# Two attentions of a fused kernel: unit loops as run-time loops instead of written out, and the causal mask added by a matmul instead of cut out by GpSimd

## The chip, the cores and the metric

The kernel runs on one core of one Trainium2 chip, as one program of 2840 us. The metric is device microseconds of one execution, lower is better. The engines of the core run their own instruction streams and meet at semaphores: TensorE (PE; its weight loads have a row of their own, PEld), VectorE (DVE), ScalarE (ACT), GpSimd (POOL) and SyncE (SP), which here does nothing but issue DMAs. A "q" behind an engine's name marks its sequencer: register operations, branches and DMA issues.

## The reference

```python
# x (8, 512, 256), ctx (8, 1601, 256), 16 heads of 16
def _L0_xattn_ref(query, key, value, ...):
    q = (query @ Wq.T + bq).reshape(B, -1, HEADS, HEAD_DIM)
    k = (key @ Wk.T + bk).reshape(B, -1, HEADS, HEAD_DIM)
    v = (value @ Wv.T + bv).reshape(B, -1, HEADS, HEAD_DIM)
    attn = jax.nn.softmax(einsum('bqhd,bkhd->bhqk', q, k) * scale)
    return einsum('bhqk,bkhd->bqhd', attn, v).reshape(B, -1, DIM) @ Wo.T + bo
...
def _attention(x, wq, wk, wv, wo):      # self attention of the second layer
    ...                                 # q, k rotated (rope), 16 heads of 16
    causal = jnp.triu(jnp.ones((S, S), bool), k=1)
    scores = jnp.where(causal, -jnp.inf, scores)
    attn = jax.nn.softmax(scores, axis=-1)
    ...
h = x + _attention(_rmsnorm(x, g1), wq, wk, wv, wo)
y = h + _moe(_rmsnorm(h, g2), w_router, wg, wu, wd)      # 8 experts, top 2
...
x = x + _L0_xattn_ref(_layernorm(x), ctx_1024, ctx_1024, ...)
x = x + _L0_ffn_ref(_layernorm(x), ...)
```

## The kernel before, in words

The stages follow one another: `prepare_weights`, `project_inputs` (q, k and v of the cross attention; its middle is a run-time loop of 3 iterations, L216), the cross attention, `invert_denominators`, `project_self` (q, k and v of the self attention), the causal self attention, `finish_self`, `route` and `experts`. Both attentions are one function, called with kv = 1601 and `causal` false (names `att_cross_...`), then with kv = 512 and `causal` true (names `att_self_...`).

A unit is one batch and one group of 4 heads, so there are 8 × 4 = 32 units. Inside a unit the scores are computed twice:

- `maxima` (L663): scores with queries on the partitions, in pieces of 401 keys (64 pieces in a unit of the cross attention) or of 128 to 512 keys (16 pieces in the causal one), only for their maxima. DVE reduces each piece to a negated maximum (L744). In the causal attention a further matmul, L666, adds a mask (ident × `mask_q`) in PSUM. POOL splits the negated maxima of a unit into three bf16 parts (`split`, L790 to L794), PE turns them (L672), ACT copies them and sends them by DMA into rows of `q_pack`, so that the next scores come out with the maximum subtracted.
- `scores` (L682): transposed scores, keys on the partitions, in STEPS steps of a unit (13 key tiles × 4 heads = 52 in the cross attention, 4 × 4 = 16 in the causal one), into three PSUM banks. ACT takes the exponential of each (L840).
- `products` (L697): after every 4 steps, fp32 matmuls of the 4 heads' values against the exponentials. In the causal attention POOL cuts first (`cut_later`, L803): one affine_select per step sets to 0 what lies beyond the diagonal in the 128x128 block on it, and the products wait for `cut_done`. In the cross attention they wait for ACT's `exp_done`.

The pieces of `maxima` are of the next two units and are spread between the steps by the table `step_of`. SP loads the packs of q and k (L590, L593: 12 DMAs per unit, for the unit 3 later), the values (L601, and L605 for a last partial tile: 4 or 8 DMAs per unit) and sends the results out (L610). In the causal attention a unit of SP is: wait for `st_done`, 12 loads, wait for `pv_done`, 4 loads of values, wait for `o_read`, one store. POOL's queue also loads the experts' gate and up weights during the causal attention (`gate_up_beside`), one DMA per unit.

On each engine the units 1 to 28 stand in a Python loop (`for i in range(units // 4 - 1): for r in range(1, 5)`), thus every unit's instructions are written out in the program, with constants as semaphore values and DMA addresses. Unit 0 and the last 3 units stand outside of it.

Of the kernel before, what the change touches and what calls it, by code (L numbers as in the profile page):

```python
# [8 lines left out]
ALU = mybir.AluOpType  # L9
# [3 lines left out]
P = 128  # L13
# [4 lines left out]
GH = 4  # L18
GROUPS = HEADS // GH
GR = GH * HD  # L20
SEQ = 512
# [20 lines left out]
MROWS = SROWS + 3  # L42
# [27 lines left out]
def prepare_weights(nc, w, keep):  # L70

    with ExitStack() as stack:
# [12 lines left out]
        with nc.Block() as block:  # L85
# [50 lines left out]
            @block.vector  # L136
            def _(dve):
                nc.vector.memset(keep["ln_eps"][:, :], LN_EPS)
                nc.vector.memset(keep["rms_eps"][:, :], RMS_EPS)
                dve.wait_ge(raw_in, 16 * 4)  # L140
                nc.vector.tensor_copy(by_dim[:, :, :].rearrange("p c (i d h) -> p (c i) d h", d=HD, h=P // HD),
                                      raw["Wo"][:, :, :].rearrange("p c (i h d) -> p (c i) d h", d=HD, h=P // HD))\
                  .then_inc(by_dim_ready, 1)
                for k, n in enumerate(("WqT", "WkT", "WvT", "WoT")):
                    dve.wait_ge(turned_ready, k + 1)
                    if n in ("WqT", "WkT"):
                        nc.vector.tensor_copy(keep[n][:, :, :].rearrange("p c (d h) -> p c d h", d=HD),
                                              turned[k][:, :, :].rearrange("p c (h d) -> p c d h", d=HD))
                    else:
                        nc.vector.tensor_copy(keep[n][:, :, :], turned[k][:, :, :])  # L150
                dve.wait_ge(consts_in, 16)
                for n in ("ident", "mask_q", "before"):
                    last = nc.vector.tensor_copy(keep[n + "_b"][:, :], keep[n][:, :])
                last.then_inc(turned_kept, 1)
                dve.wait_ge(turned_kept, 1)
# [306 lines left out]
def attention(nc, q_parts, k_parts, v_rows, out_rows, kv, causal, keep, units, beside=None):  # L462
# [7 lines left out]
    STEPS = NT * GH  # L470
# [20 lines left out]
    with ExitStack() as stack:  # L491
# [17 lines left out]
        m_rows_in = p.sem("m_rows_in")  # L509
        st_done = p.sem("st_done")  # L510
        exp_done = p.sem("exp_done")
        cut_done = p.sem("cut_done")
        pv_done = p.sem("pv_done")
        s_done = p.sem("s_done")
        s_read = p.sem("s_read")
# [69 lines left out]
        with nc.Block() as block:  # L585
            @block.sync
            def _(sp):
# [46 lines left out]
                for r in range(VBUFS - 1):  # L634
                    load_v(Unit(0, r))
                unit(Unit(0, 0), units - 1, False)
                for i in range(units // 4 - 1):
                    for r in range(1, 5):
                        unit(Unit(i, r), 3)
                for r in range(1, 4):  # L640
# [6 lines left out]
            def _(pe):  # L647
# [28 lines left out]
                def scores(u, s):  # L676
                    t, j = s // GH, s % GH
                    rows = tiles[t][1]
                    q0 = t * P if causal else 0

                    pe.wait_ge(exp_done, u.n * STEPS + s - bank_age(s) + 4)
                    mm = nc.tensor.matmul(ps_st[bank_of_step[s]][0:rows, q0:SEQ], kp[u.buf][0:MROWS, j, t * P:t * P + rows],  # L682
                                          qp[u.buf][0:MROWS, j, q0:SEQ], start=True, stop=True)
                    mm.then_inc(st_done, 1)

                def products(u, t):
                    rows = tiles[t][1]
                    q0 = t * P if causal else 0
                    if t == 0:
                        pe.wait_ge(v_in[u.vbuf], u.loads(VBUFS) * VLOADS)  # L690
                        pe.wait_ge(o_read, u.n + 1)
                    if causal:
                        pe.wait_ge(cut_done, u.n * STEPS + (t + 1) * GH)
                    else:
                        pe.wait_ge(exp_done, u.n * STEPS + t * GH + GH - 1 + 4)
                    for j in range(GH):
                        nc.tensor.matmul(ps_o[j * VW:(j + 1) * VW, q0:SEQ],  # L697
                                         va[u.vbuf][0:rows, t, j, :],
                                         pr[0:rows, (u.odd * STEPS + t * GH + j) % RING, q0:SEQ],
                                         start=(t == 0), stop=(t == NT - 1)).then_inc(pv_done, 1)  # L700
# [17 lines left out]
                    maxima(*event[1:])  # L718
                pe.wait_ge(ones_set, BUFS + 2 * VBUFS + 1)
                unit(Unit(0, 0), units - 1, False)  # L720
                for i in range(units // 4 - 1):
                    for r in range(1, 5):
                        unit(Unit(i, r), 3)
                for r in range(1, 4):
# [4 lines left out]
            def _(dve):  # L729
# [21 lines left out]
                for event in before_all():  # L751
                    maxima(*event[1:])
                unit(Unit(0, 0), units - 1)
                for i in range(units // 4 - 1):
                    for r in range(1, 5):
                        unit(Unit(i, r), 3)
                for r in range(1, 4):
# [3 lines left out]
            def _(pool):  # L761
# [33 lines left out]
                      .then_inc(m_split, 1)  # L795

                def cut_later(u, s):
                    q0 = s // GH * P
                    pool.wait_ge(exp_done, u.n * STEPS + s + 4)  # L800
                    pool.sem_inc(pool_turn, 1)
                    diagonal = pr[:, (u.odd * STEPS + s) % RING, q0:q0 + P]
                    nc.gpsimd.affine_select(out=diagonal, in_=diagonal, pattern=[[1, P]], base=0, channel_multiplier=-1,  # L803
                                            compare_op=ALU.is_ge, fill=0.0).then_inc(cut_done, 1)

                def unit(u, after):
                    for s in range(STEPS):
                        cut_later(u, s)
                        if s == 0 and after >= 1:
                            split(u.next(1))  # L810
                    if beside:
                        beside[1](pool, u.i + u.r // 4, u.r % 4)

                if causal:
                    split(Unit(0, 0))
                    unit(Unit(0, 0), units - 1)
                    for i in range(units // 4 - 1):
                        for r in range(1, 5):
                            unit(Unit(i, r), 3)
                    for r in range(1, 4):  # L820
                        unit(Unit(units // 4 - 1, r), 3 - r)
                else:
                    for i in range(units // 4):
                        for r in range(4):
                            split(Unit(i, r))

            @block.scalar
            def _(act):
# [41 lines left out]
                copy_max(Unit(0, 0), False)  # L870
                send_max(Unit(0, 0))
                unit(Unit(0, 0), units - 1, False)
                for i in range(units // 4 - 1):
                    for r in range(1, 5):
                        unit(Unit(i, r), 3)
                for r in range(1, 4):
# [801 lines left out]
def experts(nc, hn_rows, sums, out, keep, tiles, tokens):  # L1678
# [5 lines left out]
    with ExitStack() as stack:  # L1684
# [56 lines left out]
        with nc.Block() as block:  # L1741
# [161 lines left out]
            def _(dve):  # L1903
# [36 lines left out]

CONSTANTS = (("ident", P), ("mask_q", P), ("before", P), ("cos_q", SEQ), ("sin_q", SEQ),
             ("cos_k", SEQ), ("sin_k", SEQ), ("iota_left", EXPERTS), ("iota_tile", 96), ("iota_count", 64), ("iota_lane", P),
             ("token", 32), ("spare_row", 1),
             ("lt8", EXPERTS * EXPERTS))
# [2 lines left out]
def shape_constants():  # L1949
# [9 lines left out]
    out = {  # L1959
        "ident": np.eye(P, dtype=np.float32),  # L1960
        "mask_q": later,
        "before": (i[:, None] < i[None, :]).astype(np.float32),
        "cos_q": cos * np.float32(SCALE), "sin_q": sin * np.float32(SCALE), "cos_k": cos, "sin_k": sin,
        "iota_left": np.tile(EXPERTS - e, (P, 1)),
# [30 lines left out]
def build(nc, a, out, batches=8):  # L1995
# [18 lines left out]
    with ExitStack() as stack:  # L2014
# [7 lines left out]
        for n, w in (("bq", KC), ("bk", KC), ("g1", KC), ("bv", DIM), ("bo", DIM), ("g2", DIM), ("ln_eps", 1),  # L2022
                     ("rms_eps", 1)):
            keep[n] = p.sb(f"keep_{n}", [P, w])
        for n in ("ident", "mask_q", "before"):
            keep[n + "_b"] = p.sb(f"keep_{n}_b", [P, P], BF16)
        keep["w_router"] = p.sb("keep_w_router", [P, KC, EXPERTS])
        prepare_weights(nc, a, keep)
# [42 lines left out]
```

## Time and profile before

| | before |
|---|---|
| time, median of 3 runs | 2840.01 us (2840.0 to 2841.16) |
| profiled execution, its time | 2840.01 us |
| its span | 2838.3 us |
| PE busy over the span | 2564.8 us, 90% |
| DVE busy | 1778.4 us, 63% |
| ACT busy | 1454.2 us, 51% |
| POOL busy | 737.4 us, 26% |
| DMA engines, mean busy share of 16 | q1 44.5%, q0 5.6%, q10 0.4% |
| instruction queues | q8 1.44 MB 0.2%, q14 0.79 MB 0.1% |

The span is from the first to the last record of the slowest core; the execution's time was 1.7 us more. PE's matmuls overlap, so what a matmul adds is read from the distance between two starts, not from its duration. The cross attention lies in 305 to 1495 us or so of the span and the causal one in 1729 to 2050.

### The profile page before, as it was taken

Reading aid. Unit: us, or ns where it says so; the run is one execution under the profiler, and the core shown is the slowest. Engines: PE = TensorE matmul, PEld = TensorE weight load, DVE = VectorE, ACT = ScalarE, POOL = GpSimd, SP = SyncE. Lnnn points to the kernel's source line nnn. Section 1 sums busy time; section 2 is a strip of 40 time slices with the busy share of each in tenths; the row PEclk is TensorE's granted clock in tenths of the full one; section 3 lists DMA queues with packets and bytes.
Section 4 is the critical chain, followed back from the end, with each engine's and each line's share of the span. In section 5 each row is a group of like instructions: output and inputs, shape, how many; then the busy total and the mean of one; then the engine's idle time right before and its main releaser. Section 6 shows DMA issues by size and latency. Waiting matters only on the chain. (4 is left out here: it accounts for less than half of the span.)

```text
span 2838.3 us, 47367 instructions
## 1 busy us (share of the span) xinstructions
PE 2564.8 (90%) x14174; PEld 1298.8 (46%) x14175; DVE 1778.4 (63%) x3809; ACT 1454.2 (51%) x2957; POOL 737.4 (26%) x1327
## 2 busy tenths in 40 slices
PE   6998699999999999999994885999784799999996
PEld 4665133333333333333331552444354577777774
DVE  4665688888888888888871775777445322222221
ACT  2333177777777777777774553777611122222221
POOL 2444300000000000000000564666533433333332
PEclk9999599999999999999998997999986999999998
DMA  6776935555555454555512766998675121111223
GB/s 201 225 228 188 115 37 63 66 66 66 66 66 65 59 62 59 64 60 62 66 20 77 228 221 115 167 163 160 128 225 156 21 33 30 33 31 31 33 31 78
DMA packets 494440, 274.39 MB, mean 97 GB/s; under 512 B 309248, under 2 KB 462736, under 8 KB 494064
## 3 DMA queue, kind: packets, MB, share of 16 engines
q1 hardware_dynamic: 472176, 239.77, 44.5%
q0 software_dynamic: 16192, 30.16, 5.6%
q10 hardware_dynamic: 5888, 2.24, 0.4%
q8 instruction: 88, 1.44, 0.2%
q14 instruction: 96, 0.79, 0.1%
HBM read 172.15 MB, written 103.31 MB: 97 GB/s over the span
## 5 line engine op out<-in xcount | busy, mean ns | idle before, releaser
L744 DVE TENSOR_REDUCE att_cross_neg_max<-att_cross_ps_s 128x1 f32<-128x401 f32 x2048 | 1027.2, 567 | 167.9 <-PE att_cross_ps_s L663 165.5
L840 ACT ACTIVATE att_cross_probs<-att_cross_ps_st 128x512 f32<-128x512 f32 (+1 forms) x1664 | 879.5, 601 | 288.5 <-PE att_cross_ps_st L682 276.3
L663 PE MATMUL att_cross_ps_s<-att_cross_k_pack,att_cross_q_pack 96*128 96x401 bf16 x2048 | 655.7, 343 | 29.2 <-DMA att_cross_q_pack<-q_parts 28.7
L682 PE MATMUL att_cross_ps_st<-att_cross_q_pack,att_cross_k_pack 99*128 99x512 bf16 (+1 forms) x1664 | 630.2, 382 | 6.5 <-ACT att_cross_probs L840 5.0
L697 PE MATMUL att_cross_ps_o<-att_cross_probs,att_cross_v_tiles 128*32 128x512 f32 (+1 forms) x3328 | 443.0, 604 | 0.1
L663 PEld LDWEIGHTS att_cross_ps_s<-att_cross_k_pack,att_cross_q_pack 96*128 96x128 bf16 x2048 | 201.0, 98 | 389.5 <-DVE att_cross_neg_max L744 242.9
L682 PEld LDWEIGHTS att_cross_ps_st<-att_cross_q_pack,att_cross_k_pack 99*128 99x128 bf16 (+1 forms) x1664 | 163.7, 99 | 303.4 <-ACT att_cross_probs L840 192.0
L790 POOL CAST att_cross_neg_max_parts<-att_cross_neg_max_merged 128x16 bf16<-128x16 f32 x32 | 6.3, 197 | 1131.9 <-DVE att_cross_neg_max_merged L737 1131.9
L744 DVE TENSOR_REDUCE att_self_neg_max<-att_self_ps_s 128x1 f32<-128x128 f32 (+3 forms) x512 | 222.8, 485 | 100.9 <-PE att_self_ps_s L666 97.7
L840 ACT ACTIVATE att_self_probs<-att_self_ps_st 128x256 f32<-128x256 f32 (+3 forms) x512 | 201.6, 437 | 89.5 <-PE att_self_ps_st L682 80.9
L1921 DVE COPY moe_hiddenT<-moe_ps_h 128x256 f32<-128x256 f32 x142 | 60.3, 424 | 297.0 <-PE moe_ps_h L1824 297.0
L1878 ACT ACTIVATE moe_silu<-moe_ps_g 128x352 f32<-128x352 f32 x142 | 65.9, 464 | 300.9 <-PE moe_ps_u L1816 300.9
L1834 PE MATMUL moe_ps_y<-top_wd_sb,moe_hiddenT 128*128 (+1 forms) x852 | 196.0, 379 | 1.1 <-DVE moe_hiddenT L1922 1.1
L663 PE MATMUL att_self_ps_s<-att_self_k_pack,att_self_q_pack 96*128 96x128 bf16 (+3 forms) x512 | 152.6, 308 | 47.5 <-DMA att_self_q_pack<-q_parts 47.1
L1816 PE MATMUL moe_ps_g<-top_wg_sb,moe_rowsT 128*128 x568 | 192.8, 462 | 0.0
L1816 PE MATMUL moe_ps_u<-top_wu_sb,moe_rowsT 128*128 x568 | 192.1, 461 | 0.0
L1776 POOL DMA_INDIRECT sums<-moe_y,moe_target x71 | 113.4, 1598 | 280.4 <-ACT moe_y L1884 135.9
L1834 PEld LDWEIGHTS moe_ps_y<-top_wd_sb,moe_hiddenT 128*128 128x128 f32 (+1 forms) x852 | 161.6, 190 | 35.1 <-issue 1.4
L803 POOL TENSOR_SCALAR_AFFINE_SELECT att_self_probs<-att_self_probs 128x128 f32<-128x128 f32 x512 | 144.7, 292 | 106.9 <-ACT att_self_probs L840 97.1
L1915 DVE TENSOR_TENSOR moe_hidden<-moe_ps_u,moe_silu 128x352 f32<-128x352 f32 x142 | 73.5, 517 | 133.1 <-ACT moe_silu L1878 133.1
L682 PE MATMUL att_self_ps_st<-att_self_q_pack,att_self_k_pack 99*128 99x256 bf16 (+3 forms) x512 | 148.8, 303 | 3.8 <-ACT att_self_probs L840 1.8
L1816 PEld LDWEIGHTS moe_ps_u<-top_wu_sb,moe_rowsT 128*128 128x128 f32 x568 | 108.5, 191 | 60.7 <-issue 1.0
(220 smaller groups left out, 2865.4 us busy)
## 6 DMA issues: line engine op xcount, KB each, us to landing
att_cross_k_pack<-k_parts SPq DMA_DIRECT2D x192, 200.1 KB, 7.6
k_parts<-in_part SPq DMA_DIRECT2D x72, 256.0 KB, 3.3
in_rows<-in_ctx_dram SPq DMA_DIRECT2D x24, 512.0 KB, 4.4
v_rows<-in_v_biased SPq DMA_DIRECT2D x24, 512.0 KB, 2.9
att_cross_q_pack<-q_parts SPq DMA_DIRECT2D x192, 64.0 KB, 8.1
att_cross_v_tiles<-v_rows SPq DMA_DIRECT2D x128, 96.0 KB
att_self_k_pack<-k_parts SPq DMA_DIRECT2D x192, 64.0 KB, 3.7
att_self_q_pack<-q_parts SPq DMA_DIRECT2D x192, 64.0 KB, 3.7
```

Of the source, the lines that this page charges most:

```text
L663: mm = nc.tensor.matmul(ps_s[bank][:, 0:w], qp[v.buf][0:SROWS, j, q * P:(q + 1) * P], kp[v.buf][0:SROWS, j, s:s + w], start=True, stop=not ...
L682: mm = nc.tensor.matmul(ps_st[bank_of_step[s]][0:rows, q0:SEQ], kp[u.buf][0:MROWS, j, t * P:t * P + rows], qp[u.buf][0:MROWS, j, q0:SEQ], ...
L697: nc.tensor.matmul(ps_o[j * VW:(j + 1) * VW, q0:SEQ], va[u.vbuf][0:rows, t, j, :], pr[0:rows, (u.odd * STEPS + t * GH + j) % RING, q0:SEQ] ...
L744: nc.vector.tensor_reduce(nmax[v.odd][:, j * QT + q, i:i + 1], ps_s[bank][:, 0:w], AX.X, ALU.max, negate=True).then_inc(s_read, 1)
L803: nc.gpsimd.affine_select(out=diagonal, in_=diagonal, pattern=[[1, P]], base=0, channel_multiplier=-1, compare_op=ALU.is_ge, fill=0.0).the ...
L840: nc.scalar.activation(pr[0:rows, (u.odd * STEPS + s) % RING, q0:SEQ], ps_st[bank_of_step[s]][0:rows, q0:SEQ], ACT.Exp).then_inc(exp_done, 1)
L1776: pool.indirect_dma_start(out=sums, in_=y[t.par][:, :], in_offset=None, compute_op=ALU.add, out_offset=bass.IndirectOffsetOnAxis(ap=target ...
L1816: last = nc.tensor.matmul(ps[half][:, 0:HHALF], xT[t.par][:, i, :], wt[:, bass.ds(at, HHALF)], start=(i == 0), stop=(i == KC - 1))
L1834: last = nc.tensor.matmul(ps_y[:, :], hT[half][0:CW[c], c, :], wd[0:CW[c], bass.ds(at, DIM)], start=(half == 0 and c == 0), stop=(half == ...
L1878: nc.scalar.activation(sil[half][:, :], ps_g[half][:, 0:HHALF], ACT.Silu).then_inc(sil_ready, 1)
L1915: nc.vector.tensor_tensor(h[half][:, :], ps_u[half][:, 0:HHALF], sil[half][:, :], ALU.mult)\
L1921: nc.vector.tensor_copy(hT[half][:, 0:CH - 1, :], ps_h[half][:, 0:CH - 1, :])
```

## The change

It has three parts.

1. On SP, PE, DVE and ACT of both attentions the Python loop over i becomes a run-time loop, `Fori(0, units // 4 - 1)`: 7 iterations of 4 units, 6 branches back. POOL gets a run-time loop of 8 iterations over all its units. Semaphore values and DMA addresses inside the loops depend on the loop's register.
2. The diagonal blocks of the causal attention's transposed scores get their mask in PSUM, by a second matmul (ident × `mask_kv`, 128x128, bf16) behind each of `scores`; `cut_later` and `cut_done` go, and the products wait for `exp_done`. POOL is left with `split` and the weight DMA.
3. The constant `mask_kv` is added: 128 more columns (64 KB) in the constants' DMA and one more copy to bf16.

In the built program the loop bodies (4 units) of the cross attention have 2255 instructions on PE (weight loads and register operations counted), 522 on DVE, 654 on ACT and about 240 on SP; of the causal attention 895, 130, 222 and about 180. The body of project_inputs' loop, in both kernels, has 683 on PE. In the cross attention's body on PE 487 of the 2255 are register operations, waits or branches.

```diff
-                for n in ("ident", "mask_q", "before"):
+                for n in ("ident", "mask_q", "mask_kv", "before"):
                     last = nc.vector.tensor_copy(keep[n + "_b"][:, :], keep[n][:, :])
...
                     unit(Unit(0, 0), units - 1, False)
-                for i in range(units // 4 - 1):
+                with sp.Fori(0, units // 4 - 1) as i:       # likewise on PE, DVE and ACT
                     for r in range(1, 5):
                         unit(Unit(i, r), 3)
...
                     mm = nc.tensor.matmul(ps_st[bank_of_step[s]][0:rows, q0:SEQ], kp[u.buf][0:MROWS, j, t * P:t * P + rows],
-                                          qp[u.buf][0:MROWS, j, q0:SEQ], start=True, stop=True)
+                                          qp[u.buf][0:MROWS, j, q0:SEQ], start=True, stop=not causal)
+                    if causal:
+                        mm = nc.tensor.matmul(ps_st[bank_of_step[s]][0:rows, q0:q0 + P], keep["ident_b"][:, :],
+                                              keep["mask_kv_b"][:, :], start=False, stop=True)
                     mm.then_inc(st_done, 1)
...
-                    if causal:
-                        pe.wait_ge(cut_done, u.n * STEPS + (t + 1) * GH)
-                    else:
-                        pe.wait_ge(exp_done, u.n * STEPS + t * GH + GH - 1 + 4)
+                    pe.wait_ge(exp_done, u.n * STEPS + t * GH + GH - 1 + 4)
...
-                def cut_later(u, s):
...
-                if causal:
-                    split(Unit(0, 0))
-                    unit(Unit(0, 0), units - 1)
...
+                with pool.Fori(0, units // 4) as i:
+                    for r in range(4):
+                        split(Unit(i, r))
+                        if beside:
+                            beside[1](pool, i, r)
...
-CONSTANTS = (("ident", P), ("mask_q", P), ("before", P), ...
+CONSTANTS = (("ident", P), ("mask_q", P), ("mask_kv", P), ("before", P), ...
+        "mask_kv": np.ascontiguousarray(later.T),
```

On PE in the cross attention, before:

```order
L682 MATMUL att_cross_ps_st<-att_cross_q_pack,att_cross_k_pack 128x512 [waits att_cross_exp_done]
L663 MATMUL att_cross_ps_s<-att_cross_k_pack,att_cross_q_pack 128x401 [waits att_cross_s_read]
L697 MATMUL att_cross_ps_o<-att_cross_probs,att_cross_v_tiles 32x512 [waits att_cross_exp_done]
L697 MATMUL att_cross_ps_o<-att_cross_probs,att_cross_v_tiles 32x512 x3
L682 MATMUL att_cross_ps_st<-att_cross_q_pack,att_cross_k_pack 128x512 [waits att_cross_exp_done]
L663 MATMUL att_cross_ps_s<-att_cross_k_pack,att_cross_q_pack 128x401 [waits att_cross_s_read] x2
```

and after, at the same place of a unit (line numbers are one or two less: L663 is now L662, L682 is L681 and L697 is L696):

```order
L680 REGISTER_ALU
L681 MATMUL att_cross_ps_st<-att_cross_q_pack,att_cross_k_pack 128x512 [waits att_cross_exp_done]
L661 REGISTER_ALU
L662 MATMUL att_cross_ps_s<-att_cross_k_pack,att_cross_q_pack 128x401 [waits att_cross_s_read]
L696 MATMUL att_cross_ps_o<-att_cross_probs,att_cross_v_tiles 32x512 [waits att_cross_exp_done]
L696 MATMUL att_cross_ps_o<-att_cross_probs,att_cross_v_tiles 32x512 x3
L661 REGISTER_ALU
L662 MATMUL att_cross_ps_s<-att_cross_k_pack,att_cross_q_pack 128x401 [waits att_cross_s_read]
L680 REGISTER_ALU
L681 MATMUL att_cross_ps_st<-att_cross_q_pack,att_cross_k_pack 128x512 [waits att_cross_exp_done]
```

The matmuls stand in the same order; a register operation stands ahead of each that waits for a value inside the loop, save the products here, whose value is the one of a neighbour.

On PE in the causal attention, before:

```order
L682 MATMUL att_self_ps_st<-att_self_q_pack,att_self_k_pack 128x256 [waits att_self_exp_done]
L663 MATMUL att_self_ps_s<-att_self_k_pack,att_self_q_pack 128x384 [waits att_self_s_read]
L666 MATMUL att_self_ps_s<-top_keep_mask_q_b,top_keep_ident_b 128x128
L697 MATMUL att_self_ps_o<-att_self_probs,att_self_v_tiles 32x384 [waits att_self_cut_done]
L697 MATMUL att_self_ps_o<-att_self_probs,att_self_v_tiles 32x384 x3
L682 MATMUL att_self_ps_st<-att_self_q_pack,att_self_k_pack 128x128 [waits att_self_exp_done]
```

and after:

```order
L680 REGISTER_ALU
L681 MATMUL att_self_ps_st<-att_self_q_pack,att_self_k_pack 128x256 [waits att_self_exp_done]
L684 MATMUL att_self_ps_st<-top_keep_mask_kv_b,top_keep_ident_b 128x128
L661 REGISTER_ALU
L662 MATMUL att_self_ps_s<-att_self_k_pack,att_self_q_pack 128x384 [waits att_self_s_read]
L665 MATMUL att_self_ps_s<-top_keep_mask_q_b,top_keep_ident_b 128x128
L696 MATMUL att_self_ps_o<-att_self_probs,att_self_v_tiles 32x384 [waits att_self_exp_done]
L696 MATMUL att_self_ps_o<-att_self_probs,att_self_v_tiles 32x384 x3
L680 REGISTER_ALU
L681 MATMUL att_self_ps_st<-att_self_q_pack,att_self_k_pack 128x128 [waits att_self_exp_done]
L684 MATMUL att_self_ps_st<-top_keep_mask_kv_b,top_keep_ident_b 128x128
```

Each step has one more matmul (L684) between the scores and the next piece, and the products wait for ACT instead of POOL.

On SP in the causal attention, before, the end of one unit and the start of the next:

```order
L590 DMA att_self_k_pack<-k_parts 16x4x512
L593 DMA att_self_q_pack<-q_parts 16x4x512
L601 DMA att_self_v_tiles<-v_rows 128x4x16 [waits att_self_pv_done]
L601 DMA att_self_v_tiles<-v_rows 128x4x16 x3
L610 DMA out_rows<-att_self_out_buf 128x512 [waits att_self_o_read]
L590 DMA att_self_k_pack<-k_parts 16x4x512 [waits att_self_st_done]
L593 DMA att_self_q_pack<-q_parts 16x4x512
```

and after, the last loads of a unit and its store:

```order
L589 DMA att_self_k_pack<-k_parts 16x4x512
L592 DMA att_self_q_pack<-q_parts 16x4x512
L589 DMA att_self_k_pack<-k_parts 16x4x512
L592 DMA att_self_q_pack<-q_parts 16x4x512
L600 ISA [waits att_self_pv_done]
L600 DMA att_self_v_tiles<-v_rows 128x4x16
L600 ISA
L600 DMA att_self_v_tiles<-v_rows 128x4x16
...
L600 ISA
L600 DMA att_self_v_tiles<-v_rows 128x4x16
L608 REGISTER_ALU
L609 ISA [waits att_self_o_read]
L609 DMA out_rows<-att_self_out_buf 128x512
```

An ISA row is a fused operation on registers that forms an address; each DMA whose address comes from a register also takes a MOVE at run time, as in project_inputs' loop. The waits are at the same places.

## Rows read from the trace of the kernel before

**Rows 1.** Busy time of each engine in two windows: cross, then causal attention.

```profile
core 0: us, PE busy (x) PEld busy (x) DVE busy (x) ACT busy (x) POOL busy (x), PEclk, DMA share, GB/s
305.00:1495.00 1190.00, 1185.35 (x6928) 392.03 (x6932) 1031.67 (x2080) 869.44 (x1683) 35.08 (x135) 0.98 0.51 61
1729.00:2050.00 321.00, 291.34 (x2592) 135.70 (x2592) 222.83 (x512) 219.94 (x577) 187.89 (x672) 0.99 0.83 152
```

**Rows 2.** Timeline of PE in the cross attention: start, duration, instruction.

```profile
1014.63 0.34 PE L663 MATMUL att_cross_ps_s<-att_cross_k_pack,att_cross_q_pack 96*128 96x401 bf16 x1
1014.80 0.38 PE L682 MATMUL att_cross_ps_st<-att_cross_q_pack,att_cross_k_pack 99*128 99x512 bf16 x1
1015.02 0.51 PE L663 MATMUL att_cross_ps_s<-att_cross_k_pack,att_cross_q_pack 96*128 96x401 bf16 x2
...
1015.67 1.06 PE L697 MATMUL att_cross_ps_o<-att_cross_probs,att_cross_v_tiles 128*32 128x512 f32 x8
1016.67 0.34 PE L663 MATMUL att_cross_ps_s<-att_cross_k_pack,att_cross_q_pack 96*128 96x401 bf16 x1
```

**Rows 3.** Source line L672, one per unit: min/median/max ns, first and last start.

```profile
L672 PE MATMUL att_cross_ps_s<-top_keep_ident_b,att_cross_neg_max_parts x32: 217/219/289, 339.1 to 1483.0; 128*128 128x128 bf16 x32
...
L672 PE MATMUL att_self_ps_s<-top_keep_ident_b,att_self_neg_max_parts x32: 216/221/222, 1737.8 to 2036.0; 128*128 128x128 bf16 x32
```

**Rows 4.** PE's waits in 1745:2030: what it waited for: us, times, longest.

```profile
PE att_self_ps_s L663 <- DMA att_self_q_pack<-q_parts: 19.3, 23, 2.0
```

**Rows 5.** Timeline of SP's queue in the causal attention.

```profile
1889.38 0.43 SPq L590 DMA_DIRECT2D att_self_k_pack<-k_parts  x1
1889.85 0.43 SPq L593 DMA_DIRECT2D att_self_q_pack<-q_parts  x1
...
1895.73 3.37 SPq L601 DMA_DIRECT2D att_self_v_tiles<-v_rows  x4
1899.14 0.51 SPq L610 DMA_DIRECT2D out_rows<-att_self_out_buf  x1
1899.69 0.43 SPq L590 DMA_DIRECT2D att_self_k_pack<-k_parts  x1
```

**Rows 6.** Source line L216, the loop of project_inputs.

```profile
L216 PEldq ALU_OP  x3: 32/32/32, 84.1 to 210.3; - x3
L216 PEldq COMPARE_BRANCH  x3: 83/220/226, 84.2 to 210.4; - x3
...
L216 DVEq ALU_OP  x3: 40/40/40, 90.8 to 217.0; - x3
```

**Rows 7.** DMA queues in 85:230: packets, MB, share of 16 engines.

```profile
q8 instruction: 1, 0.02, 0.1%
```

**Rows 8.** DMA queues in 360:1440.

```profile
q8 instruction: 51, 0.84, 0.4%
```

**Rows 9.** Source line L590, loads of k: their issue, and to landing.

```profile
L590 SPq DMA_DIRECT2D att_self_k_pack<-k_parts x192: 311/427/2257, 1720.6 to 2021.2; - x192
...
DMA to landing us min/median/max: 2.3/4.4/25.9
```

**Rows 10.** Timeline of PE in the causal attention.

```profile
1892.07 0.22 PE L666 MATMUL att_self_ps_s<-top_keep_mask_q_b,top_keep_ident_b 128*128 128x128 bf16 x1
1892.13 0.33 PE L682 MATMUL att_self_ps_st<-att_self_q_pack,att_self_k_pack 99*128 99x384 bf16 x1
```

**Rows 11.** Source line L320, register work of stores inside project_inputs' loop.

```profile
L320 SPq FUSED_REGOPS  x90: 37/37/42, 40.1 to 222.8; - x90
L320 SPq MOVE k_parts<-in_part x72: 29/29/29, 40.1 to 215.3; - x72
```

**Rows 12.** Source line L803: its row, and who waited for it (us, times).

```profile
L803 POOL TENSOR_SCALAR_AFFINE_SELECT att_self_probs<-att_self_probs x512: 282/292/297, 1744.8 to 2049.0; 128x128 f32<-128x128 f32 x171
...
  PEld att_self_ps_o L697: 8.8, 39
  PE att_self_ps_o L697: 0.3, 1
```

More of the change, by code:

```diff
@@ L511, in attention @@
         exp_done = p.sem("exp_done")
-        cut_done = p.sem("cut_done")
         pv_done = p.sem("pv_done")
@@ L720, in _ @@
                 unit(Unit(0, 0), units - 1, False)
-                for i in range(units // 4 - 1):
+                with pe.Fori(0, units // 4 - 1) as i:
                     for r in range(1, 5):
@@ L753, in _ @@
                 unit(Unit(0, 0), units - 1)
-                for i in range(units // 4 - 1):
+                with dve.Fori(0, units // 4 - 1) as i:
                     for r in range(1, 5):
@@ L795, in split @@
                       .then_inc(m_split, 1)
-                def cut_later(u, s):
[L799 to L812, printed above, removed]
-                if causal:
-                    split(Unit(0, 0))
-                    unit(Unit(0, 0), units - 1)
[L817 to L825, printed above, removed]
+                with pool.Fori(0, units // 4) as i:
[3 more added lines that the diff above has]
+                            beside[1](pool, i, r)
+                if beside and beside[2]:
+                    beside[2](pool)
             @block.scalar
@@ L872, in _ @@
                 unit(Unit(0, 0), units - 1, False)
-                for i in range(units // 4 - 1):
+                with act.Fori(0, units // 4 - 1) as i:
                     for r in range(1, 5):
@@ L1939, in experts @@
         p.clear()
-CONSTANTS = (("ident", P), ("mask_q", P), ("before", P), ("cos_q", SEQ), ("sin_q", SEQ),
+CONSTANTS = (("ident", P), ("mask_q", P), ("mask_kv", P), ("before", P), ("cos_q", SEQ), ("sin_q", SEQ),
              ("cos_k", SEQ), ("sin_k", SEQ), ("iota_left", EXPERTS), ("iota_tile", 96), ("iota_count", 64), ("iota_lane", P),
@@ L2024, in build @@
             keep[n] = p.sb(f"keep_{n}", [P, w])
-        for n in ("ident", "mask_q", "before"):
+        for n in ("ident", "mask_q", "mask_kv", "before"):
             keep[n + "_b"] = p.sb(f"keep_{n}_b", [P, P], BF16)
```

## The prediction

> **What bounds the kernel now.** I read the busy time by windows first, because the change touches two stages only. In the cross attention PE is busy for 1185.35 of 1190 us and DVE for 1031.67 [rows 1]; the timeline shows why that is a real bound. Matmuls start back to back: a piece takes 0.17 us (1014.63 to 1014.80), a step's scores 0.22 (to 1015.02), a group of products 1.00 (1015.67 to 1016.67) [rows 2]. The transposes of the maxima, one per unit, start from 339.1 to 1483.0, so 31 periods give 36.9 us per unit [rows 3]. Whatever stops PE there is added to the time.
>
> In the causal attention PE is busy for 291 of 321 us, no other engine comes above 223, but the DMA engines are at 0.83 [rows 1]. 31 periods of 1737.8 to 2036.0 give 9.62 us per unit [rows 3]. PE waited for the q load 19.3 us in the 285 of 1745:2030 [rows 4], that is 0.65 per unit of 29.6 units. So PE alone would need 8.97 or less. What it waits for is SP's queue, which never rests: twelve loads at 0.47 us (1889.38 to 1889.85), four of values in 3.41 (1895.73 to 1899.14), a store in 0.55 (to 1899.69) make 9.6 [rows 5], which is the period. Two chains of nearly one length, then, SP's 9.6 ahead of PE's 8.97.
>
> **The change part by part.** The profiled execution took 2840.01 us at a span of 2838.3, and the median is the same 2840.01; the sum is made against that.
>
> *Register operations on PE in the cross attention.* A body of 4 units has 487 sequencer operations, 122 per unit; one such ALU_OP takes 32 ns [rows 6]. All exposed they would be 122 × 0.032 = 3.9 us per unit, 109 in the loop's 28 units. I take 0: the nearest rows are the branch and ALU_OP of project_inputs, and behind them stand matmuls of 0.17 to 0.22 us each [rows 2], during which the sequencer has room for 32 ns more. On DVE 64 reduces per unit take 32.2 us (1031.67 / 32) and 64 × 0.040 = 2.6 more [rows 6] stay under 36.9. Range 0 to 109.
>
> *Branches back in the cross attention.* Six of them. Those of project_inputs on PE took 0.08 to 0.23 us [rows 6], but its body of 683 instructions was on chip: the instruction queue moved one block of 0.02 MB in that window [rows 7]. In the cross attention it moved 51 blocks in 1080 us, every block once, without a gap on PE [rows 8]. After the change PE's body is 2255 instructions, more than three times the one that stayed. If the target must be fetched, PE stands for a transfer's way: a DMA took 2.3 us at least and 4.4 at the median from issue to landing [rows 9]. With 4.4: 6 × 4.4 = 26. If all stays on chip, 6 × 0.22 = 1.3. If DVE (522) and ACT (654) miss as well, each at another moment, 3 × 26 = 79; DVE has only 4.7 us per unit to catch up. I take 26, since the buffers of PSUM between the engines are few but the three branches lie close together.
>
> [...]
>
> *The mask matmul in the causal attention.* 16 per unit. The same matmul exists in the other half (L666): from its start at 1892.07 to the next at 1892.13 is 0.06 us [rows 10], 16 × 0.058 = 0.93. PE's chain becomes 8.97 + 0.93 = 9.90 us per unit.
>
> *SP in the causal attention.* Each DMA now takes a MOVE, 29 ns, and most a fused operation, 37 [rows 11]: 66 ns. The loads of q and k took 427 ns at the median and 311 at the least [rows 9], so some 115 ns of each is standing at a full queue, and the 66 can go there; for the 5 DMAs of values and results I count them, 5 × 0.066 = 0.3. SP's chain becomes 9.9 as well. At most 17 × 0.066 and a little for waits, 1.4; at least 0.
>
> With both chains at 9.9 the waits of either for the other no longer vanish behind one that is clearly longer. Before, PE's own irregularity cost nothing; I add 0.2 (an estimate, a third of the 0.65 that it waited). Period 10.1, 0.48 more than 9.62, over 31 periods 15 us. The lower end is PE's 9.90 alone, 0.28 × 31 = 9. The upper is SP's 9.6 + 1.4 = 11.0, 1.4 × 31 = 43.
>
> *The cut that goes.* POOL's 512 affine_selects took 292 ns each, and PE waited for them 0.3 us in all, its weight loads 8.8 [rows 12]. Removing them gives 0 to 9; I take 0, since those waits were beside a PE that had time. What POOL leaves of room is worth nothing: the DMA of weights on its queue is the same.
>
> *The rest.* Six branches of the causal loops at 0.22: 1.3. The constant: 64 KB more at 152 GB/s [rows 1] is 0.4 us and a copy on DVE about 0.2: 0.6.
>
> Sum: 0 + 26 + 15 + 0 + 1.3 + 0.6 = 43, so 2840 + 43 = **2883 us**.
>
> **The rivals.**
>
> *A, code stays on chip.* The cross branches cost 1.3 instead of 26. For it: the looped body of project_inputs ran from one fetch [rows 7]; against it: the body now is 3.3 times as long, and no row shows one of that size. Time: 2840 + 1.3 + 15 + 1.3 + 0.6 = 2858.
>
> *B, the register operations do show in the cross attention.* PE's sequencer must not only issue, it must be ahead; after a wait it has a register operation between it and the next matmul. If half of the 3.9 us per unit came out, 2 × 28 = 56: 2883 + 56 = 2939. Against it: pieces and steps each leave 0.17 us.
>
> *C, SP's register work is fully exposed.* Causal period 11.0: 43 instead of 15, with the branches 26: 2840 + 26 + 43 + 2 = 2911.
>
> *D, on the other side: the causal unit stays SP's and the code stays on chip.* Of PE's 8.97 some is waiting for ACT and DVE, in which a mask matmul costs nothing; if half a microsecond of the 0.93 falls there, PE stays at 9.4, under SP's 9.6, and if SP's 66 ns go into its queue's standing time, nothing is longer than before. Then 2840 + 1.3 + 1.3 + 0.6 = 2843, and up to 9 less if the weight loads' waits on POOL count, 2834. It decides where PE's gain in length stays under 0.65 per unit; for it speaks the full DMA at 0.83, against it the clean 0.06 of each added matmul and the branches.
>
> **How the numbers follow.** Forecast 0.52, A 0.2, B 0.1, C 0.08, D 0.1. The range: the forecast's own lies between the least fetch, 6 × 2.3 = 14 with 9 in the causal attention, 2865, and the three engines' misses, 2883 + 53 = 2936, of which I take the lower half, 2865 to 2910. To hold 8 in 10 it has to reach A at 2858 less its own causal spread of 6, and C at 2911: 2850 to 2920. B and D are left out. About 0.2%, 5.7 us, is what a measurement of this kernel can tell from no change: faster by more needs D's lower end, 0.04; within it D's upper end, 0.07; slower 0.89.
>
> **What would show it.** In the profile after, L671 in the cross attention should stay 36.9 apart inside an iteration, with a gap on PE of 2 to 5 us every fourth unit (right for the fetch, A if it is below 0.3), and the instruction queue should move about as many blocks again as before in the stage, not few. Register operations should leave the 0.17 and 0.22 steps as they are; B is right if they are 0.2 and 0.25. In the causal attention the added matmul, L684, should add 0.06 each, the period be near 10.1, and PE's wait for the q load fall from 0.65 to about 0.2 per unit; a period of 11 with a growing wait for q is C, one of 9.6 is D. I am wrong altogether if PE waits in the cross attention for DVE or ACT in every unit, or if a stage that neither loop touches moves by more than 1 us.

## The result, and the profile after

The changed kernel takes 2910.6 us (2909.8 to 2915.4) against 2840.6: ratio 1.0249, 95% interval 1.0231 to 1.0267, 70 us slower. The forecast was 2883, with a range of 2850 to 2920: slower was right, by 43 where it was 70. The profiled execution took 2918.7 us, 8 more than that median, with a span of 2916.9, 78.6 more than before; its stages divide the 78.6. Source line L671 of the changed kernel, which answers to [rows 3]:

```profile
L671 PE MATMUL att_cross_ps_s<-top_keep_ident_b,att_cross_neg_max_parts x32: 216/219/286, 342.3 to 1545.9; 128*128 128x128 bf16 x32
...
L671 PE MATMUL att_self_ps_s<-top_keep_ident_b,att_self_neg_max_parts x32: 216/216/311, 1801.9 to 2113.8; 128*128 128x128 bf16 x32
```

Cross attention: 1203.6 us from first to last instead of 1143.9, 59.7 more. Causal: 311.9 instead of 298.2, 13.7 more, a period of 10.06 (forecast: 10.1). All else together: 5.2, of it 3.2 ahead of the first turn.

The 59.7 lie at the six branches. The other units still take 36.98 us. Counted from a unit's first transposed scores, the two at a branch take some 39.8 and 44; counted from its turn, one unit takes it all, 46.2 to 48.1. PE at the first branch (timeline: start, duration), and the busy times in windows around it (the columns are those of [rows 1]):

```profile
533.73 0.34 PE L662 MATMUL att_cross_ps_s<-att_cross_k_pack,att_cross_q_pack 96*128 96x401 bf16 x1
536.47 0.61 PE L681 MATMUL att_cross_ps_st<-att_cross_q_pack,att_cross_k_pack 99*128 99x512 bf16 x1 [2.39 <-issue]
536.86 0.54 PE L662 MATMUL att_cross_ps_s<-att_cross_k_pack,att_cross_q_pack 96*128 96x401 bf16 x1
539.43 0.61 PE L681 MATMUL att_cross_ps_st<-att_cross_q_pack,att_cross_k_pack 99*128 99x512 bf16 x1 [2.02 <-issue]
```

```profile
500.00:532.00 32.00, 32.00 (x193) 11.01 (x192) 28.19 (x57) 24.40 (x48) 0.83 (x4) 1.00 0.62 74
532.00:540.00 8.00, 3.55 (x17) 0.93 (x15) 2.71 (x6) 2.02 (x4) 0.00 (x0) 0.77 0.03 8
540.00:550.00 10.00, 10.00 (x34) 2.47 (x32) 4.81 (x9) 4.51 (x8) 0.00 (x0) 0.50 0.44 42
550.00:565.00 15.00, 15.00 (x91) 5.20 (x90) 12.99 (x27) 11.35 (x22) 0.00 (x0) 1.00 1.02 128
```

PE stops twice, for no releaser that the profile shows: 2.74 us from start to start where 0.17 is usual, and 2.57. Its granted clock (the column before the last two) falls between the two stops: it is 1.00 in 532:536 and 0.50 in 536.3:549.9, with PE busy except for the second stop. In 540:550 that gives 34 matmuls in 10 us; at 1.00 it is 6 per us. All six branches are alike (PE's waits in 360:1540):

```profile
PE att_cross_ps_st L681 <- issue: 28.9, 12, 2.8
```

So of the 9.95 us that a branch costs (59.7 / 6) PE stands 4.8, in two stops, and what is left, 5.1, is the half clock's. The queue q8 carries PE's instructions: with PE's loop alone in the causal attention it moved 2 blocks in 1770:2030 instead of 17, and q14 its 22 as before. In 360:1540 of the changed kernel q8 moved 79 blocks (1.29 MB, 16 KB each); before, it moved 53 in 360:1480. So the loop fetches blocks again, as the prediction's sign had it. At each of the six branches one was begun 0.9 to 1.1 us after the branch's start, in the first stop, and one 4.1 to 4.7 us after it, in the second.

In the causal attention the branches took 0.22 us and the wait for the q load is gone, 1.2 us against 19.3 [rows 4]; a smaller one, for POOL's part of the maxima, stands in its place (waits of PE in 1810:2100), and the added matmul costs 0.06 (1941.69 to 1941.75):

```profile
PE att_self_ps_s L671 <- POOL att_self_neg_max_parts L793: 4.6, 26, 0.2
PE att_self_ps_s L662 <- DMA att_self_q_pack<-q_parts: 1.2, 2, 0.8
```

```profile
1941.69 0.22 PE L684 MATMUL att_self_ps_st<-top_keep_mask_kv_b,top_keep_ident_b 128*128 128x128 bf16 x1
1941.75 0.22 PE L662 MATMUL att_self_ps_s<-att_self_k_pack,att_self_q_pack 96*128 96x128 bf16 x1
```

### The profile page after: what moved, and what is told of

It is laid out like the page before. It is cut to its first block and busy times, and to the rows that moved or that the text cites. A ratio compares the mean times of both kernels' runs of the same rounds, so it can differ in the third digit from the quotient of the medians.

```text
span 2916.9 us, 57933 instructions
## 1 busy us (share of the span) xinstructions
PE 2630.9 (90%) x14686; PEld 1338.9 (46%) x14687; DVE 1780.8 (61%) x3810; ACT 1461.8 (50%) x2957; POOL 593.5 (20%) x815
## 3 DMA queue, kind: packets, MB, share of 16 engines
q10 hardware_dynamic: 5888, 2.24, 0.4%
## 5 line engine op out<-in xcount | busy, mean ns | idle before, releaser
L662 PE MATMUL att_cross_ps_s<-att_cross_k_pack,att_cross_q_pack 96*128 96x401 bf16 x2048 | 666.2, 348 | 29.9 <-DMA att_cross_q_pack<-q_parts 29.4
L681 PE MATMUL att_cross_ps_st<-att_cross_q_pack,att_cross_k_pack 99*128 99x512 bf16 (+1 forms) x1664 | 641.9, 389 | 35.1 <-issue 28.9
L696 PE MATMUL att_cross_ps_o<-att_cross_probs,att_cross_v_tiles 128*32 128x512 f32 (+1 forms) x3328 | 452.7, 617 | 0.1
L662 PEld LDWEIGHTS att_cross_ps_s<-att_cross_k_pack,att_cross_q_pack 96*128 96x128 bf16 x2048 | 203.2, 99 | 403.8 <-DVE att_cross_neg_max L743 232.8
L681 PEld LDWEIGHTS att_cross_ps_st<-att_cross_q_pack,att_cross_k_pack 99*128 99x128 bf16 (+1 forms) x1664 | 165.6, 100 | 339.6 <-ACT att_cross_probs L818 192.6
L1899 DVE COPY moe_hiddenT<-moe_ps_h 128x256 f32<-128x256 f32 x142 | 60.2, 424 | 297.1 <-PE moe_ps_h L1802 297.1
L662 PE MATMUL att_self_ps_s<-att_self_k_pack,att_self_q_pack 96*128 96x128 bf16 (+3 forms) x512 | 155.9, 309 | 29.0 <-DMA att_self_q_pack<-q_parts 28.9
L681 PE MATMUL att_self_ps_st<-att_self_q_pack,att_self_k_pack 99*128 99x256 bf16 (+3 forms) x512 | 154.6, 305 | 3.7 <-issue 2.1
L696 PEld LDWEIGHTS att_cross_ps_o<-att_cross_probs,att_cross_v_tiles 128*32 128x32 f32 (+1 forms) x3328 | 66.4, 108 | 154.1 <-ACT att_cross_probs L818 129.3
```

The costliest lines, as they stand in the source:

```text
L662: mm = nc.tensor.matmul(ps_s[bank][:, 0:w], qp[v.buf][0:SROWS, j, q * P:(q + 1) * P], kp[v.buf][0:SROWS, j, s:s + w], start=True, stop=not ...
L696: nc.tensor.matmul(ps_o[j * VW:(j + 1) * VW, q0:SEQ], va[u.vbuf][0:rows, t, j, :], pr[0:rows, (u.odd * STEPS + t * GH + j) % RING, q0:SEQ] ...
L1899: nc.vector.tensor_copy(hT[half][:, 0:CH - 1, :], ps_h[half][:, 0:CH - 1, :])
```

## The experiments: the cross attention

| run (on the kernel before) | time | ratio, interval | cross | causal |
|---|---|---|---|---|
| before | 2840.6 | | 1143.9 | 298.2 |
| all three parts | 2910.6 | 1.0249, 1.0231–1.0267 | 1203.6 | 311.9 |
| PE's loop, cross | 2900.8 | 1.0205, 1.0188–1.0222 | 1204.1 | 299.5 |
| the same, with a hint | 2842.8 | 1.0003, 0.9993–1.0013 | 1143.9 | 300.0 |
| the same, head at a block's start | 2879.7 | 1.0143, 1.0129–1.0158 | 1180.9 | 298.2 |
| SP's, DVE's, ACT's loops, cross | 2853.9 | 1.0046, 1.0031–1.0060 | 1156.9 | 301.6 |
| all loops, mask as before | 2897.0 | 1.0186, 1.0169–1.0203 | 1203.5 | 296.0 |
| mask matmul alone | 2853.1 | 1.0035, 1.0025–1.0045 | 1144.0 | 309.3 |
| SP's loop, causal | 2846.8 | 1.0019, 1.0010–1.0029 | 1145.2 | 305.7 |
| PE's loop, causal | 2837.9 | 0.9990, 0.9981–0.9999 | 1144.2 | 293.4 |
| PE, DVE, ACT, POOL loops, causal | 2834.9 | 0.9984, 0.9975–0.9993 | 1144.1 | 292.5 |
| and the store on ACT's queue | 2836.3 | 0.9983, 0.9974–0.9992 | 1143.8 | 291.8 |
| instead, the turn two pieces later | 2830.8 | 0.9958, 0.9944–0.9971 | 1144.2 | 286.3 |

Each ratio is against the kernel before as it was timed in the same rounds (medians of 2840.5 to 2843.1), so the times of two lines can differ by up to 3 us for that alone. The last two columns are the distance between the first and the last turn of a stage in the profile, 31 units, in us. Runs whose causal attention is the one of before (lines 3 to 6 of the table) have 298.2 to 301.6 there, so a difference of 3 us in one profile says nothing by itself; the ratios decide.

**PE's loop alone, in the cross attention.**

```diff
-                for i in range(units // 4 - 1):
+                with pe.Fori(0, units // 4 - 1) as i:      # if not causal
```

> The kernel before with the run-time loop on PE alone and in the cross attention alone. Theory F (fetch): the whole loss of the cross attention is PE's branch back, whose target has left the instruction memory; two stops of about 2.7 us at each of 6 branches, and a granted clock of 0.5 for 6 to 12 us behind them. Then it costs what the cross attention lost in the changed kernel's profile, 59.7 us: 2840 + 60 = 2900, with units of 36.98 us in between and two of 39.8 and 44 at a branch. Rival E (every engine): DVE's and ACT's loops take their share; then PE's alone costs well under 60, about 25 to 40 (2865 to 2880). Rival R (register operations): the other units would be longer than 36.98.

2900.8 us and 60.2 more in the stage, as theory F had it. The whole loss of the cross attention is PE's branch.

2842.8, nothing left of the 60, with the register operations, some 120 per unit, still there. The rows of the branches, without and with the hint (source line; min/median/max ns):

```profile
L722 PEldq COMPARE_BRANCH  x7: 83/3758/3877, 531.6 to 1478.7; - x7
```

```profile
L722 PEldq BRANCH_PREFETCH_HINT  x7: 36/36/55, 383.3 to 1270.4; - x7
...
L722 PEldq COMPARE_BRANCH  x7: 88/340/402, 530.7 to 1417.9; - x7
```

q8 moved 68 blocks in 360:1480 against 53 before, so the code was still fetched again, but not in the branch. Without the hint (PE's loop alone) a block was begun in each of the six branches, 0.9 to 1.6 us after its start, and the branch ended 1.3 to 1.5 us after that block had landed; at the first, 531.59 to 535.01, the block took 532.59 to 533.55. With the hint no block was begun in any of the six: the last one ahead of a branch was begun 10.8 to 12.4 us before it, and the next 1.0 to 1.7 us after its start, when the branch, 0.34 to 0.40 us long, was over. The stop was a fetch of instructions, and the fall of the clock was its consequence: both went. The whole changed kernel with hints was not run.

**The head of the loop at a block's start.** `head_slot={PE: 0}`.

> As the run with PE's loop in the cross attention alone, but the loop's first instruction lies at the start of a block of 256 instructions instead of some ten instructions before the end of one. Theory F2: the second stop at a branch is the fetch of the block behind the target's, which there has no time to arrive; with 256 instructions (some 16 us) ahead of it, it arrives in time. Then one gap of about 2.8 us per branch instead of two. If the granted clock then doesn't fall, 2842 + 6 x 2.8 = 2859; if it falls as before (3 to 5 us per branch), 2877 to 2889. Rival: the second stop has another cause (it follows every refilled branch); then two gaps and 2900.

2879.7: one stop per branch, and the clock falls all the same (timeline, then windows):

```profile
532.80 0.34 PE L663 MATMUL att_cross_ps_s<-att_cross_k_pack,att_cross_q_pack 96*128 96x401 bf16 x1
535.74 0.60 PE L682 MATMUL att_cross_ps_st<-att_cross_q_pack,att_cross_k_pack 99*128 99x512 bf16 x1 [2.59 <-issue]
```

```profile
536.00:545.00 9.00, 9.00 (x29) 2.49 (x31) 4.99 (x9) 5.11 (x9) 0.00 (x0) 0.50 0.32 31
```

37.0 / 6 = 6.2 per branch: the six stops took 2.7 more than a usual step in the mean (2.49 to 3.05 from start to start), and 3.5 is left for the clock, inside the forecast of 2877 to 2889. A second block was fetched here as well, begun 4.1 to 4.5 us after the branch's start, and PE did not stop for it. So the second stop was the block behind the target's. A block holds some 256 instructions by the trace: in 360:1440 of the kernel before PE has 13031, and q8 moved 51 blocks, 255.5 for each.

**A body of 1905 instructions, in 8 blocks.**

> PE's loop in the cross attention with a smaller body: the products of the inner 11 of 13 key tiles are one bf16 matmul of 128 columns each on a constant (so the output leaves out most of the attention's values), 1905 instead of 2255 instructions, laid from the start of a block, so 8 blocks of 256. [...]

One profile, 2724.4 us with that work left out: the branch still took 3.3 to 3.9 us, with a block of q8 begun 0.9 to 1.6 us after its start, six times of six. 895 instructions stay on chip (the causal loop of the changed kernel: branches of 0.22 us, 1 block on q8 in 1840:2100), 1905 don't. Why 8 blocks are too many was not separated further, and no size between the two was tried.

```profile
L726 PEldq COMPARE_BRANCH  x8: 83/3314/3887, 377.3 to 1311.8; - x8
```

**The loops of SP, DVE and ACT.**

> The kernel before with run-time loops on SP, DVE and ACT in the cross attention, PE's written out. DVE's body has 522 instructions and ACT's 654. Theory F: their branches took 0.05 to 0.07 us in the changed kernel, PE is never kept waiting: 2840 to 2843, cross units 36.98. Rival E: a stop of one of them shows once PE no longer stops at the same place, with 2 to 4 us per branch: 2852 to 2866.

The rival was right: 13.0 in the stage, 2.2 per branch. DVE, whose branch row shows 0.06 us, stands 2.5 us behind it (its waits in 360:1500):

```profile
DVE att_cross_neg_max L749 <- issue: 15.3, 6, 2.7
```

ACT stands as well: its exponential at 534.98 had its scores from a matmul of 533.42. Which of the two costs PE its time, and whether SP's loop does, was not tried apart. PE waits 0.8 to 1.1 us at each of these branches, and its clock stays at 1.00 behind five of the six; behind the last (a wait of 1.02 us, to 1284.67) it is 0.50 in 1286.5:1289.9. In the changed kernel this lies under PE's own stop and costs nothing more: all loops give 59.6, PE's alone 60.2. The stops overlap; they don't add.

## The experiments: the causal attention

**The mask matmul alone** (the diff's second and third part).

> The kernel before with the mask matmul in place of POOL's cut, every loop written out as before. Theory M: the causal attention lost 13.7 us in the changed kernel because PE's own chain per unit is now longer (0.93 us more against 0.65 that it waited), and not by register work. Then the period is 10.0 instead of 9.62 here too, 31 x 0.4 = 12 us: 2853, and PE's wait for the q load all but goes. Rival S: SP's register work made the period; then it stays near 9.6 to 9.8 and the time at 2840 to 2846.

2853.1, period 9.98: 11.1 of the changed kernel's 13.7 in the stage. Theory M holds. The two parts tried alone also add up to the result: 58.7 us for PE's cross loop and 11.0 for the mask, each against the median of its rounds (2842.1), are 69.7 of 70.

**All loops, with the mask as before.**

> The kernel before with all run-time loops, on POOL too, and POOL's cut kept. Theories F and M together: 60 in the cross attention, and in the causal one only what SP's register work adds, 0 to 0.3 us per unit (0 to 9 us): 2900 to 2909. Rival S: the causal attention loses its 14 here too, 2914. If DVE's, ACT's and SP's loops in the cross attention cost anything, this run is above the one with PE's loop alone by more than its causal attention explains.

2897.0, where I had expected 2900 to 2909, and 296.0 in the causal attention. The interval overlaps with the one of PE's cross loop alone, and 296.0 is near the spread of 298.2 to 301.6, so this run only suggests that something in the loops pays there. The next ones test it.

**SP's loop alone.**

> The kernel before with one run-time loop: SP's, in the causal attention. The prediction had it cost up to 0.3 us per unit. Theory D: a DMA whose address comes from a register is cheaper to issue here (375 ns against 427 for k and q, 389 against 507 for the values, in the run with all loops), MOVE and fused operation included no dearer, so SP's chain falls from 9.6 to 9.3 per unit and PE's wait for the q load shrinks: period 9.45 to 9.6, the time 0 to 5 us less than before. Rival S: 0.3 more per unit, 9 us slower.

5 to 6 us slower: my new theory D fell, and the prediction's step was about right: 0.24 us per unit by the profile and 0.17 by the ratio (5.4 / 31), against the 0.3 it counted. k and q are issued in 375 ns instead of 427 [rows 9], but MOVE (29 ns), FUSED_REGOPS (37 ns) and the space between take more than that. A gain, if there is one, comes from another engine's loop.

**PE's loop alone, then those of DVE, ACT and POOL with it.** SP issues took up to 2 us at times, and most of those over 0.7 us fell on an instruction fetch (27 of 32 in 1765:2030, where 67 of all 461 issues do). One such place in the kernel before (timeline of SP):

```profile
1793.11 1.94 SPq L590 DMA_DIRECT2D att_self_k_pack<-k_parts  x1
```

A 16 KB block was fetched from 1793.0 on, for 1.7 us.

> The kernel before with one run-time loop: PE's, in the causal attention. Theory I (instruction fetches): in the kernel before, 32 of 461 DMA issues of SP in 1765:2030 took over 0.7 us, 28 of them at the moment of an instruction fetch, most of these PE's blocks of 16 KB; what they took over 0.45 us is 0.95 us per unit of SP's chain. PE's loop of 880 instructions stays on chip, so its 17 fetches there go. SP's chain falls by 0.6 to 0.8 from 9.6, below or near PE's 8.97: period 9.0 to 9.3, 10 to 19 us less: 2821 to 2830. Rival N: the long issues and the fetches only fall together; then the period stays at 9.6 and the time at 2840.

> The kernel before with run-time loops on PE, DVE, ACT and POOL in the causal attention and SP's written out. Theory I: the fetches of the other engines (8 KB each) go too, a little more of SP's time comes free, and SP keeps its issues without register work: period 9.0 to 9.2, the time at or 0 to 3 us below the run with PE's loop alone. Rival: register work on DVE, ACT or POOL's chain to the turned maxima eats it; then 0 to 10 us above that run.

2837.9 and 2834.9, periods 9.46 and 9.44 against 9.62. Theory I forecast too much, periods of 9.0 to 9.3 and 10 to 19 us less; the ratios give 3 us (0 to 5) and 5 (2 to 7). PE's body there has 765 instructions by the trace, not 880. The fetches for PE in 1770:2030, before and with the four loops (queue: packets, MB, share); those of q14, for other engines, fell from 22 to 8 (with PE's loop alone q8 falls to 2 and q14 stays at 22):

```profile
q8 instruction: 17, 0.28, 0.6%
```

```profile
q8 instruction: 3, 0.05, 0.1%
```

With the four loops PE's wait for q went, but only 0.18 of its 0.65 us per unit came back, since another wait took the rest (waits of PE in 1770:2030, before, then with four loops):

```profile
PE att_self_ps_s L663 <- DMA att_self_q_pack<-q_parts: 17.1, 21, 2.0
```

```profile
PE att_self_ps_s L672 <- POOL att_self_neg_max_parts L804: 11.9, 27, 0.6
```

Before, PE waited for POOL only 1.0 us in that window; the wait for q stood ahead of the turn and gave POOL that time. Of SP's long issues many stayed: 32 before, 30 with PE's loop and 26 with four in 1765:2030, and what they took over 0.45 us fell from 26.6 to 15.2 and 12.3 us. Those at a fetch went from 27 to 12 and 5, so others came in their place: fetches aren't the only cause, and that they are one is supported, not shown.

**The store on ACT's queue** (SP's `send_out` moved behind ACT's copy, one step later), with the four loops.

> As the run before, and the store of a unit's result goes out on ACT's queue instead of SP's (0.55 us per unit less for SP, as much more for ACT). If SP's chain is still the longer one (theory: SP 8.7 to 9.0 against PE's 8.9), up to 0.2 us per unit, 6 us, less; if PE's chain sets the period, no change; if ACT's queue delays the exponentials, up to 15 us more.

No difference from the run before it (1.4 us between the medians, in overlapping intervals). SP waited for PE 32.6 us in 1770:2030 instead of 17.0, so it no longer sets the period.

**The turn two pieces later.**

```diff
-    KT = 3 if causal else 6
+    KT = 5 if causal else 6
```

> As the run with loops on PE, DVE, ACT and POOL in the causal attention (2834.9, period 9.44), and PE turns a unit's maxima two pieces of the next unit later (KT = 5 instead of 3). In that run PE no longer waited for the q load, but 0.46 us per unit for POOL's last part of the maxima (11.9 us, 27 times in 260 us). Theory P: with two pieces, 0.4 us and more of other work, in between, this wait goes and PE's own 8.98 or SP's chain sets the period: 9.0 to 9.15, 9 to 13 us less: 2822 to 2826. Rival: SP's chain is right behind (9.04 per unit in that run, its waits included); then the wait for the q load comes back and the period stays above 9.3, the time above 2831.

2830.8, ratio 0.9958: the wait for POOL is gone, 3.8 us of waits for q are back in 260 us, and the period is 9.24, between theory and rival. Most of its units in the second half take 8.92 to 8.95; the first ten take 9.0 to 10.5. This version is 12 us (8 to 16 by the interval) faster than the kernel before and 80 faster than the changed one; the written-out cross attention is kept.

## Why the prediction was right, and where it was short

*Bounds.* Right: units of 36.98 us in the cross attention wherever PE doesn't stop, and a PE chain near 8.97 in the causal one: with four loops it is 9.44 less 0.43 of waits (11.9 us in 27.5 units), and with the later turn 8.93 in about half of the units. SP's chain was misread. It does rest: in 1745:2030 it waited 11.4 us for PE, of it

```profile
SPq L590 <- PE att_self_ps_st L682: 7.1, 14, 1.9
```

The unit of [rows 5] lasts 10.31 us (1889.38 to 1899.69) and has slow issues in it, 6.35 us for its twelve loads and 3.41 for its values; the unit behind it has 2.24 for its values and lasts 8.98. That 12 × 0.47 + 3.41 + 0.55 is just the period of 9.6 was luck. SP held PE up because some of its issues were slow, not because each unit needs 9.6.

*Register operations in the cross attention, 0.* Right: 1143.9 with the hinted loop, which has them all.

*Branches back, 26.* The mechanism was right and the size was off; this is the term that failed, 59.7 instead of 26.4. I had one stop of 4.4 us per branch; there were two, 4.8 together, so that half of the sum is near by luck, and the half clock behind them, 5.1 more, was not in the sum at all. The page of the kernel before had a sign of it, its row of the granted clock in 40 slices: the 5 is the slice from 284 to 355 us. PE stood 28.7 us for the first q load, to 305.87, and then worked at 0.50 in 305:334 though it was busy.

```profile
PEclk9999599999999999999998997999986999999998
```

The stops of all runs without a hint agree with a fetch of the branch's target: at 30 branches back in five runs a block of q8 was begun 0.9 to 1.6 us after the branch's start, and the branch ended 1.3 to 1.5 us after the block had landed. How much stays on chip the runs show for four sizes only. Bodies of 547 and 895 instructions looped with branches of 0.22 us, 547 with one block on q8 in 145 us and 895 with one in 260; with 1905 and 2255, blocks were fetched again at each branch. The body of project_inputs is the one of 547, by the trace and not the 683 that I counted.

*DVE's and ACT's misses.* That they lie beside PE's was right in the sum; alone they cost 2.2 per branch.

*Mask, 15 with SP's part.* Right in size: 13.7, the period 10.06 against 10.1, of it 0.36 by the mask (9.98). The 0.2 in it was for waits between two equal chains, and those did not come: PE waited 1.2 us for q in 290, 0.04 per unit, where I had 0.2. What stands there is 0.16 of waits for POOL, and nearly every unit takes 10.00 (9.94 with the mask alone). That the two sizes are alike is luck.

*SP, 0.3.* That 115 ns of each load were standing at a full queue was my estimate from [rows 9]; no row shows what that time goes to, and with SP's loop the issue fell by 52 ns. The 0.3 was about right for SP's loop by itself (0.17 to 0.24), and hidden in the changed kernel, where PE is longer and the fetches are gone (1 block on q8 and 2 on q14 in 1840:2100); a gain I did not have.

*The cut, 0.* Nothing in the runs speaks against it; it was not tried by itself.

*Rivals.* A fell with the first branch; B with the hint; C and D with the period of 10.06.

*The sign of being wrong altogether.* A stage that neither loop touches was not to move by more than 1 us, and the part ahead of the first turn moved by 3.2 (339.1 to 342.3). That limit was too tight: over the other runs, none of which changes that part but for the mask's constant, the first turn lies between 339.4 and 341.2, and what follows the last turn takes 799.0 to 803.8 us (before 802.3, changed 803.1). About 1 us of the 3.2 stays unexplained.

## What to carry to other kernels

Before a long body becomes a run-time loop, count its instructions on the bounding engine: here, with 1905 and 2255, blocks were fetched again at each branch, and with 2255 the half clock behind the stops cost TensorE as much again (5.1 us per branch after stops of 4.8). A hint for the branch took all of it away (2842.8 us instead of 2900.8), and a body that fits (895 instructions, branches of 0.22 us) cost nothing that shows. In a stage held up by an issuing queue, short loops on the *other* engines were worth a little more than they cost, 0.2% here.

## What was not expected of the hardware

- One stop of TensorE of 2.2 to 2.7 us between full work (the run with the head at a block's start) was followed each time by a granted clock of 0.50, for 7 to 10 us. Of six stops of 0.8 to 1.1 us one was followed by 0.50, for 3.4 us, and five were not.
- A branch of DVE shows 0.06 us in its row and one of ACT 0.05; the 2.5 us stand behind it, as idle time before the next instruction. That they are a fetch is inferred: q14 moved 93 blocks in 360:1500 of that run, and 45 in 360:1480 before.
- Instruction fetches and slow DMA issues of SP fall together: 27 of 32 issues over 0.7 us in 1765:2030. With 14 to 15 fetches of 16 KB fewer the kernel was 3 to 5 us faster. How the one would delay the other is open.
